# A new loop order for a 32-unit attention loop: one unit's half-row matmuls moved next to the following unit's half-column ones

## The diff under test

TensorE's loop is turned. `token_weights` and `carried_outputs` of unit u - 1 move from the end of step u - 1 to step u, behind the projection of q, directly ahead of `slot_scores` and `carried_state` of unit u. `outputs(u - 1)` then stands behind these, and `turn_scores(u)` behind it, ahead of the projection of k. The two tiles of values and gate change places, and `turn_outputs(u - 1)` moves behind the first of them. The carried state moves to another PSUM bank. The lists of ScalarE, VectorE and GpSimd are put in an order that fits: the gates of both tiles in the step of their own unit, the gating ahead of the clip, the inverse root behind q's product with the sine and ahead of q's sum, and the low parts of new weights first. The first and the last step and the transition to the next block are changed to fit. The amount of arithmetic is the same.

```diff
--- before.py
+++ after.py
@@ -157,7 +157,7 @@
         ps_q, ps_k, ps_s = ps[:, 0, :], ps[:, 1, :], ps[:, 0, :]
         ps_vg = ps[:, 2:4, :]
         ps_aw = ps[:, 4:6, 0:384]
-        ps_state = ps[:, 4, 384:512]
+        ps_state = ps[:, 3, 0:DK]
         ps_p, ps_ok, ps_qet = ps[:, 6, 0:256], ps[:, 6, 256:512], ps[:, 6, 0:256]
         ps_ogt = ps[:, 7, :]
 
...
@@ -211,6 +211,10 @@
 
 
         S1_CHUNKS = ((6, slice(0, T)), (7, slice(T, 2 * T)), (6, slice(2 * T, 4 * T)))
+
+        def tiles_done(n, tt):
+
+            return TT * n + (tt + 1 if n == 0 else TT - tt)
 
         def after(eng, semaphore, count):
...
@@ -365,7 +374,7 @@
                     mm.then_inc(pe_s, 1)
 
                 def scores(u):
-                    after(pe, ve_wt, 2 * u)
+                    after(pe, ve_wt, 2 * (u - 1))
                     if u == 0:
                         pe.wait_ge(ve_qr, 1)
                     else:
@@ -393,7 +402,9 @@
 
                     b = u % B
                     after(pe, ac_state, u)
-                    pe.wait_ge(ac_val, TT * u + 1)
+                    pe.wait_ge(ac_val, TT * (u + 1))
+                    pe.wait_ge(ac_th, tiles_done(u, 1))
+                    pe.wait_ge(ve_gate, tiles_done(u, 1))
                     for h in range(2):
                         m = slice(h * M, (h + 1) * M)
                         mm = pe.matmul(ps_state[m, :], es[:, b % 2, m], val[:, b % 2, 0, h * DK:(h + 1) * DK], start=True, stop=True)
@@ -415,6 +426,8 @@
                     b = u % B
                     pe.wait_ge(ve_qet, u + 1)
                     pe.wait_ge(ac_state, u + 1)
+                    if u < LAST:
+                        pe.wait_ge(ve_at, 2 * (u + 1) + 2)
                     for h in range(2):
                         m = slice(h * M, (h + 1) * M)
                         e = es[m, b % 2, T:2 * T]
@@ -424,9 +437,9 @@
                 def carried_outputs(u):
 
                     if u < LAST:
-                        pe.wait_ge(ac_val, TT * (u + 1) + 1)
-                        pe.wait_ge(ac_th, TT * (u + 1) + 1)
-                        pe.wait_ge(ve_gate, TT * (u + 1) + 1)
+                        pe.wait_ge(ac_val, tiles_done(u + 1, 0))
+                        pe.wait_ge(ac_th, tiles_done(u + 1, 0))
+                        pe.wait_ge(ve_gate, tiles_done(u + 1, 0))
                         after(pe, ac_ogh, u)
                         after(pe, ve_ogl, u)
                     else:
...
@@ -460,6 +473,8 @@
                             pe.wait_ge(w_wo, u // B + 1)
                         if u == LAST:
                             pe.wait_ge(ve_wt, 2 * UNITS)
+                        else:
+                            pe.wait_ge(ve_qet, u + 2)
                         pe.wait_ge(ac_ogh, u + 1)
                         pe.wait_ge(ve_ogl, u + 1)
                     for tt in tiles:
...
@@ -574,25 +590,25 @@
                 def step(u):
                     scores(u)
                     project_q(u + 1)
+                    token_weights(u - 1)
+                    carried_outputs(u - 1)
                     if u == 1:
                         pe.wait_ge(s1_full, 1)
                     slot_scores(u)
                     carried_state(u)
+                    outputs(u - 1)
+                    turn_scores(u)
                     project_k(u + 1)
-                    turn_scores(u)
                     if u == 1:
                         pe.wait_ge(s1_ok, 6)
                     slots(u + 1)
+                    project_vg(u + 1, 1)
+                    turn_probs(u)
                     turn_outputs(u - 1)
                     project_vg(u + 1, 0)
-                    turn_probs(u)
-                    project_vg(u + 1, 1)
                     if u == LAST - 1:
                         turn_x1(0)
-                    token_weights(u)
-                    carried_outputs(u)
                     project_out(u - 1)
-                    outputs(u)
 
...
                 def step(u):
                     p, b = divmod(u, B)
-                    square(u - 1)
                     off_diagonal(u)
-                    gate_tanh(u, 1)
                     if b == 1:
                         if u == 1:
                             act.wait_ge(gn_ok, 1)
                         split_wo(p)
-                    swap_q(u + 1)
-                    values(u, 1)
-                    copy_state(u)
                     if b == 2 and p + 1 < PAIRS:
                         split_q(p + 1)
+                    swap_q(u + 1)
+                    copy_state(u)
+                    square(u - 1)
                     exp_scores(u)
+                    swap_k(u + 1)
+                    outputs_turned(u - 1)
+                    exp_slots(u + 1)
                     if b == 2 and p + 1 < PAIRS:
                         split_ws2(p + 1)
-                    outputs_turned(u - 1)
+                    gate_tanh(u + 1, 1)
+                    values(u + 1, 1)
+                    square_sums(u)
                     gate_tanh(u + 1, 0)
                     values(u + 1, 0)
-                    swap_k(u + 1)
-                    exp_slots(u + 1)
-                    square_sums(u)
                     if u in W2_UNITS:
                         split_w2(W2_UNITS.index(u))
                     if b == 2 and p + 1 < PAIRS:
+                        split_k(p + 1)
                         split_vg(p + 1)
-                        split_k(p + 1)
                     if u == LAST - 1:
-
-                        act.wait_ge(ld_tail, 48)
-                        act.wait_ge(pe_k, UNITS)
-                        copy(w1h[:, :, 0:512], w1raw[:, :, 0:512]).then_inc(w1_hi, 1)
-                        act.wait_ge(pe_vg, TT * UNITS)
-                        copy(w1h[:, :, 512:1024], w1raw[:, :, 512:1024]).then_inc(w1_hi, 1)
+                        high_w1(0)
 
...
@@ -986,7 +1005,8 @@
                     ve.wait_ge(ac_es, n + 1)
                     after(ve, ve_enz, n)
                     e = es[:, n % 2, T:2 * T]
-                    ve.tensor_tensor_scan(cum[:, :], e, ps_k[:, 0:T], 0.0, ALU.add, ALU.bypass).then_inc(ve_cum, 1)
+                    unread = ps_k if n == 0 else ps_s
+                    ve.tensor_tensor_scan(cum[:, :], e, unread[:, 0:T], 0.0, ALU.add, ALU.bypass).then_inc(ve_cum, 1)
 
                 def inverse_sums(n):
                     ve.wait_ge(ve_cum, n + 1)
...
@@ -1234,50 +1254,47 @@
                 def step(u):
                     p, b = divmod(u, B)
                     causal_scores(u)
-                    mean_square(u - 1)
+                    gates(u, 1)
+                    gates(u, 0)
+                    if u > 1:
+                        accumulate(u - 2)
+                    times_cos(u + 1, ps_q, qcos, pe_q, po_qr, ve_qcos)
+                    causal_weights(u - 1)
+                    scaled_scores(u)
                     if u == LAST - 1:
                         moments_x1(0)
-                    times_cos(u + 1, ps_q, qcos, pe_q, po_qr, ve_qcos)
-                    scaled_scores(u)
+                    max_scores(u)
+                    mean_square(u - 1)
+                    times_cos(u + 1, ps_k, kcos, pe_k, po_kr, ve_kcos)
                     gated(u - 1)
-                    max_scores(u)
-                    times_cos(u + 1, ps_k, kcos, pe_k, po_kr, ve_kcos)
+                    if u == LAST - 1:
+                        norm_x1(0)
                     clip(u + 1)
-                    gates(u, 1)
+                    slot_weights(u)
                     if 4 <= u < 4 + B:
                         mask_row(u - 4)
                     if u == 8:
                         any_valid()
-                    if u == LAST - 1:
-                        norm_x1(0)
-                    slot_weights(u)
-                    low_outputs(u - 1)
-                    gates(u + 1, 0)
                     if b == 2 and p + 1 < PAIRS:
                         low_ws2(p + 1)
-                    causal_weights(u)
+                    low_outputs(u - 1)
+                    cumulate(u + 1)
                     if u == LAST - 1:
                         x1_turned(0)
-                    cumulate(u + 1)
                     inverse_sums(u + 1)
-                    accumulate(u - 1)
-                    if u == LAST - 1:
-                        mean_square(u)
 
...
@@ -1432,27 +1453,27 @@
                 def step(u):
                     p, b = divmod(u, B)
                     if b == 3 and p + 1 < PAIRS:
+                        low_k(p + 1)
                         low_vg(p + 1)
+                    if u - 1 in W2_UNITS:
+                        low_w2(W2_UNITS.index(u - 1))
+                    if b == 1:
+                        low_wo(p)
+                    if b == 2 and p + 1 < PAIRS:
+                        low_q(p + 1)
+                    q_times_sin(u + 1)
                     inverse_root(u - 1)
+                    rotate_q(u + 1)
                     if u == LAST - 1:
```

(117 more changed lines are left out.)

## The computation

```python
A = jnp.where(mask, jnp.einsum('bhtd,bhjd->bhtj', q, k) * scale, 0.0)
ok = enz * jnp.einsum('bhtj,bhjm->bhtm', A, es)          # es = exp(s), enz = exp(-cumlogsumexp(s))
qv = jax.nn.softmax(ok, axis=-1)
W2 = jnp.where(mask, jnp.einsum('bhtm,bhjm->bhtj', qv * enz, es), 0.0)
o = jnp.einsum('bhtj,bhjd->bhtd', W2, v)
g = (hs @ Wg.T).reshape(B, T, H, DV)
o_n = o * jax.lax.rsqrt(jnp.mean(o * o, axis=-1, keepdims=True) + EPS) * g_norm_weight
return (o_n * (g * jax.nn.sigmoid(g))).reshape(B, T, H * DV) @ Wo.T
```

## The kernel as it stood

| what | value |
|---|---|
| median of 3 runs | 512.12 us |
| the profiled execution: its time, and the span of its instructions | 512.23 us, 510.4 us |
| granted TensorE clock, mean | 0.999 |
| TensorE matmuls (PE), busy | 500.7 us, 98% |
| VectorE (DVE), busy | 415.0 us, 81% |
| ScalarE (ACT), busy | 327.2 us, 64% |
| GpSimd (POOL), busy | 279.4 us, 55% |
| share of TensorE in the chain that ended last | 92% |
| `step(19)` of TensorE, start of its `scores` to that of the next | 246.12 to 258.92 us, 12.80 us |

### Profiler output for the unedited kernel

How to read it: one execution, slowest core, us unless ns; L and a number is a source line. 1 busy time by engine, 2 the same in 40 slices (tenths; PEclk the granted TensorE clock), 3 DMA queues, 4 the chain that set the end, 5 groups by cost and what they waited for, 6 DMA issues and landing times.

```text
span 510.4 us, 11423 instructions
## 1 busy us (share of the span) xinstructions
PE 500.7 (98%) x3750; PEld 438.3 (86%) x3750; DVE 415.0 (81%) x880; ACT 327.2 (64%) x974; POOL 279.4 (55%) x282
## 2 busy tenths in 40 slices
PE   8999999999999999999999999999999999999995
PEld 7788888888888888888888888888888867889895
DVE  6878888988888888888888888888888989777575
ACT  5676767666767676767676767676767562725633
POOL 3676756574667576757675767566756561022020
PEclk9999999999999999999999999999999999999999
DMA  8590200020002000200020002000000000000001
GB/s 297 220 421 32 89 2 22 1 88 2 22 2 90 1 21 1 89 2 22 2 88 2 22 2 89 1 21 2 2 1 3 1 0 2 2 0 22 22 1 41
DMA packets 6169, 22.36 MB, mean 44 GB/s; under 512 B 608, under 2 KB 2144, under 8 KB 4576
## 3 DMA queue, kind: packets, MB, share of 16 engines
q1 hardware_dynamic: 5840, 21.38, 11.4%
q10 hardware_dynamic: 272, 0.26, 0.2%
HBM read 20.59 MB, written 1.05 MB: 42 GB/s over the span
## 4 chain that ended last, share of the span: by engine, by line
PE 92%; issue 2%; DVE 2%; POOL 2%; DMA 1%; ACT 1%; SPq 0%; POOLq 0%; ACTq 0%; DVEq 0%
PE ps L291 54%; PE ps L376 5%; PE ps L387 3%; PE ps L446 3%; PE ps L454 3%; PE ps L445 3%; PE ps L421 3%; PE ps L377 3%; PE ps L511 2%; PE ps L534 2%; PE ps L436 1%; PE ps L422 1%; PE ps L411 1%; PE ps L405 1%; PE ps L389 1%
## 5 line engine op out<-in xcount | busy, mean ns | idle before, releaser
L675 ACT ACTIVATE rot<-ps 64x256 f32<-64x256 f32 x190 | 85.1, 448 | 42.9 <-DVE rot L964 40.2
L291 PE MATMUL ps<-xh,wh 128*128 128x256 f32 x248 | 75.7, 305 | 0.1
L1383 POOL TENSOR_TENSOR rot<-rot,con 128x256 f32<-128x256 f32 x64 | 47.6, 743 | 49.9 <-ACT rot L675 49.9
L291 PE MATMUL ps<-xh,wl 128*128 128x256 f32 x248 | 70.2, 283 | 0.0
L291 PE MATMUL ps<-xl,wh 128*128 128x256 f32 x248 | 70.1, 282 | 0.0
L1392 POOL TENSOR_TENSOR rstd<-ss,con 128x4 f32<-128x4 f32 x32 | 32.6, 1018 | 61.7 <-DVE ss L1025 61.6
L994 DVE RECIPROCAL enzT<-cum 128x256 f32<-128x256 f32 x32 | 56.1, 1753 | 1.1
L291 PE MATMUL ps<-wh,xh 128*128 128x512 f32 x128 | 55.8, 436 | 1.1 <-POOL wl L1415 1.1
L291 PEld LDWEIGHTS ps<-xh,wh 128*128 128x128 f32 x248 | 47.4, 191 | 5.6 <-issue 5.3
L1387 POOL TENSOR_TENSOR rot<-rot 128x256 f32<-128x256 f32 x64 | 47.2, 737 | 8.5
L704 ACT ACTIVATE ee<-ps,nmx 128x64 f32<-128x64 f32 x128 | 38.4, 312 | 20.8 <-DVE nmx L1006 20.7
(11 more groups left out here) (159 smaller groups left out, 1536.7 us busy)
## 6 DMA issues: line engine op xcount, KB each, us to landing
wraw<-w_pairs SPq DMA_DIRECT2D x7, 1088.0 KB, 4.9
woraw<-wo_pairs SPq DMA_DIRECT2D x8, 256.0 KB, 2.6
ctxf<-ctx_feat SPq DMA_DIRECT2D x1, 2048.0 KB, 7.6
ctxt<-ctx_tok SPq DMA_DIRECT2D x1, 2048.0 KB, 12.1
acc<-x_tok SPq DMA_DIRECT2D x1, 1024.0 KB, 8.5
w1raw<-w SPq DMA_DIRECT2D x1, 1024.0 KB, 14.1
w2s<-w SPq DMA_DIRECT2D x1, 1024.0 KB, 16.5
wraw<-w_pairs SPq DMA_DIRECT2D x3, 256.0 KB, 4.7
```

Source lines behind the costliest of these rows:

```text
L291: mm = pe.matmul(o, a, b, start=first and n == 0, stop=last and n == len(ops) - 1)
L675: return act.activation(o, i, ACT.Copy)
L1383: po.tensor_tensor(ksin[:, c], swk[:, c], sin, ALU.mult).then_inc(po_ksin, 1)
```

## Expected

TensorE, busy 98% of the span, was taken to bound the loop. Passages won 0.20 us a step, waits gave back 0.10 us: net 0.10 us in 30 steps, 3.0 us, so 509.1 us, range 503.5 to 516.0 us.

## Measured

New time over old: 1.0558, so slower.

The kernel became slower: 541.12 us (540.73 to 541.47) against 512.09 us, a ratio of 1.0558 with a 95% interval of 1.0545 to 1.0571.

A forecast was written before the change was run, and what follows sets the result against it.

The forecast's parts named there:

- Gain from fewer passages between matmul shapes, 0.20 us a step: TensorE's loop: one way out and one in fall away, about 0.30 us; a new direct passage costs 0.10 us.
- Waits of 0.10 us a step: TensorE's new waits for gated outputs and for splitting turned outputs: 0.10 us a step for both as likeliest.
- The second chain: Turned outputs to output projection: just one tile of the projection, 1.5 us, for the turned outputs to be split in.
- strongest way to the other side: Both waits in full: 0.35 us a step against 0.20 us won, slower by 4.5 us, at 516.6 us.
- The tail I leave unchanged: The part at the kernel's end, outside the 30 steps counted: forecast with no change in time.

## Afterwards

### Why the prediction was wrong

**The cause.** The prediction named the right chains and priced them far too low; the result is outside its range and on the other side. The loop became slower because the new order makes TensorE wait for the gated and turned outputs in every step: 0.35 us ahead of their transposes and 0.29 us ahead of the output projection, about 0.75 us with the matmuls right behind each wait, which take longer than without it. In every fourth step 1.17 us more go to the low part of the slot weights. With those three waits taken out and TensorE's order kept (normalisation and low part of the outputs left out), the kernel took 514.21 us instead of 541.12, 1.0036 times the kernel before.

**Gain from fewer passages between matmul shapes, 0.20 us a step: right.** Leaving the half-row group (0.21 us) and entering a group once (0.09 us) fall away, and the direct passage from the half-row to the half-column group costs 0.11 us, estimated at 0.10: 0.19 us. Without waits the new order's step is about 12.55 us against 12.80 us (an estimate, from 12.64 us measured with normalisation and low part left out); what makes the other 0.06 us of that gain was not traced. The page TensorEngine Tiling (Array Packing) of the Trainium skill, section Key Properties, says that a change of tiling mode drains TensorE. The trace agrees that each change costs something: 0.09 to 0.21 us at every border between groups, and no more between two kinds of half tiles.

**Waits of 0.10 us a step: the step that failed.** It is a term of the sum that was mis-sized: by the starts the waits are 0.64 us, over six times as much. For the gated outputs the prediction had a chain of 3.85 us over 3.65 us of matmuls. Measured were 3.95 us over 3.60 us: two small errors of the same direction made 0.35 us of a wait of 0.2 us. The second chain was never added up. It is the transposes, 0.60 us of ScalarE, 0.69 us of VectorE and the hand-overs, 2.16 us over 1.87 us of matmuls. And taking 0.10 us for both where its own figure for both in full was 0.35 us, since a wait would hide passages, had no row behind it: with the waits in place the passages show the same distances as without. Even that 0.35 us a step, its strongest way to the other side, held about half of what came.

**Both waits count in full.** The second chain starts at the matmuls that the first one holds up. With the wait for the inverse root taken away (normalisation left out), the ordinary step fell by 0.30 us and the second wait stayed at 0.28 us.

**The other engines' lists, passed over.** The prediction said nothing of the low part of the slot weights, which the new list of VectorE puts ahead of the low part of the outputs, while ScalarE makes its source only behind the high part of the outputs and an exponential. With it moved behind the low part of the outputs, the kernel took 532.67 us, 8.45 us less. The Trainium skill's page Perfetto Trace Analysis, section Per-instruction lifecycle: what the profiler-reported window actually captures, calls ScalarE's, VectorE's and GpSimd's queues "strict FIFO". The trace agrees: the subtraction for the outputs, whose source was ready at 268.87 us, began at 270.05 us, behind one whose source came at 269.58 us.

**"The tail I leave unchanged": wrong by 7.2 us, of which the first step gives back 2.0.** The half-row group and the outputs of a unit, which the first step no longer does, are done in the last one instead. In step 30 TensorE waits for VectorE's cumulated sums, since the scan now reads the bank that the next transposes write. TensorE and VectorE after:

```profile
432.56 0.40 PE L295 MATMUL ps<-wh,xl 128*128 128x512 f32 x1
435.61 1.09 PE L513 MATMUL ps<-con,acc 128*128 128x128 f32 x4 [2.65 <-DVE cum L1009]
436.35 0.56 PE L295 MATMUL ps<-woh,ogh 128*128 128x256 f32 x1
...
438.94 0.59 PE L385 MATMUL ps<-rot 128*128 128x256 f32 x2
...
431.64 1.70 DVE L1151 TENSOR_SCALAR acc<-acc,mv,root 128x256 f32<-128x256 f32 x2 [0.78 <-POOL root L1485]
...
434.79 0.67 DVE L1009 TENSOR_TENSOR_SCAN cum<-es,ps 128x256 f32<-128x256 f32 x1
```

VectorE is late there with the first layer norm. TensorE's start comes 2.8 us late (435.61 - 432.56 - 0.23). In the 2.80 us up to it TensorE was busy for 0.16 us, and from 435.60 to 438.94 us its granted clock was 0.52, about the lower of its two levels (1.2 GHz): the output projection took 2.59 us (436.35 to 438.94) instead of 1.47 us in an ordinary step. These two make 3.9 of the 4.3 us by which step 30 got longer. The 2.9 us behind it hold the moved matmuls and were not traced further. All of this is read from the trace and wasn't tried on its own.

**No slack elsewhere.** With the output projection moved behind the next scores, the kernel took 545.7 us: its wait went, and the scores waited for the rotated keys, whose cover it had been.

### What to carry to other kernels

When an order of matmuls is turned, write down for every chain through the other engines its length and the matmuls that now stand over it, and add up each pair; here the difference was paid in full in each step, and waits in one loop add when one chain starts where the other ends. Gains of a tenth of a microsecond at the borders between matmul shapes are real, but they are spent by one chain whose cover shrinks by as much. Look in the in-order lists of the other engines for an instruction of no hurry standing ahead of one that the bounding engine waits for.

### What the runs showed that was not expected

Two kinds of half-array matmuls side by side pass into one another for 0.11 us, while each costs about 0.20 us to leave towards whole-array ones (the half-column kind also where these are float32 like itself). And in TensorE's records a wait of 0.29 us can leave nothing in the idle column: the trace's list of waits has 6.8 us for the transposes of the outputs, where the starts give 10.8 us in 30 steps of the loop alone. Behind one wait of 2.8 us TensorE's granted clock fell to 0.52 for the next 3.3 us.
